# Last chunk of a scan by thirds with the expert table and loads issued inside it, and the second norm's statistics on ScalarE

## What was changed

- The statistics of the second norm (row sums, then squares about the mean, then the powers) move from VectorE to ScalarE for all chunks but the last, and ScalarE copies the logits out of PSUM for all chunks.
- Places in the order of steps change: out_proj's addition at n = 3, 4, normed rows and shift of chunk c + 2 at n = 3 and 2, the turn of the normed rows at n = 8, the end of the softplus at n = 15 between the second scan and dbu, the slots at n = 14, and the scatters and one DMA of GpSimd.
- In the last chunk the first table is computed at n = 3, and the rows and weights of the first four tiles are loaded within the chunk.
- In its step 14 GpSimd multiplies by thirds; in step 15 VectorE scans and multiplies by thirds, TensorE adds by thirds, and VectorE gates by thirds. The five filler matmuls (spin) are gone.
- From tile 8 on the second product of the blocks goes in turn to two PSUM banks, and is reported block by block.

```diff
-SCATTERS = {0: (0,), 4: (1, 2), 12: (3,), 13: (4, 5, 6), 14: (7,)}
+SCATTERS = {0: (0, 1), 9: (2,), 12: (3,), 13: (4,), 14: (5, 6, 7)}
+LAST_SCATTERS = {0: (0, 1), 2: (2, 3, 4), 11: (5,), 12: (6,), 13: (7,)}
...
+        def product(j, t):
+            if j >= FIRST and (blocks_to[j] + t) % 2:
+                return work0[:, 0:D]
+            return yp[:, 0:D] if j >= FIRST else yp[:, t * D:(t + 1) * D]
...
+                    if tiles and g > 3:              # sync engine, C rows of the last chunk
+                        if g == 4:
+                            sp.wait_ge(table_ready, 1)
+                            sp.wait_ge(hc_added, c * N + 1 + HS)
...
+                        load_rows(g - 4)
+                        load_weights(g - 4)
...
+            def post_row_sums(c):                    # ScalarE, at n == 5
...
+                for i, h in enumerate(normed_rows(c)):
+                    last = nc.scalar.activation(row[:, c % 2, i, 0:D], h, ACT.Copy, accum_out=post_sum[:, i:i + 1])
...
+                nc.scalar.mul(post_neg_mean[:, :], post_sum[:, :], -1.0 / D).then_inc(post_mean_done, 1)
+            def post_row_squares(c):                 # ScalarE, at n == 6
...
+                for i, h in enumerate(normed_rows(c)):
+                    last = nc.scalar.activation(row[:, c % 2, i, 0:D], h, ACT.Square, bias=post_neg_mean[:, i:i + 1],
+                                                accum_out=post_sum[:, i:i + 1])
...
+            def logits_out(c):                       # ScalarE, at n == 11
...
+                nc.scalar.activation(prob[:, 0, :, :].rearrange("p i e -> p (i e)"), work[k][:, 0:TPC * E], ACT.Copy)\
+                    .then_inc(soft_step, 1)
...
-                    if not more and n == N - 1:
-                        pe.wait_ge(dbu_ready, NCH * N + 1)
-                        spin(5, ident[:, :])
...
-                if j > 0:
+                if 0 < j <= FIRST:
                     pe.wait_ge(y_gated, blocks_to[j])
                 for t in range(blocks[j]):
+                    if j > FIRST:
+                        pe.wait_ge(y_gated, blocks_to[j] + t - 1)
...
+            def last_step():                         # VectorE
+                c, n = NCH - 1, N - 1
...
+                for m in range(MT):
+                    scan(c, n, m)
+                    dve.wait_ge(scanned, MT * (c * N + n + 1) + m + 1)
+                    nc.vector.tensor_tensor(hc[:, n % HS, m, :], hst[:, n % 2, m, :],
+                                            c_bc[:, n // CG % 2, n % CG, :], ALU.mult).then_inc(last_hc[1], 1)
+                dve.wait_ge(silu_done, 2 * c + 2)
+                for m in range(MT):
+                    dve.wait_ge(last_added, m + 1)
+                    last = nc.vector.tensor_tensor(yg[:, m, :], y_ps[:, m, :], gres[:, c % 2, m, :], ALU.mult)
+                last.then_inc(gated, 1)
...
+                    if more and n == N - 1:
+                        softplus_end(c + 1)
                     if n + 1 < N or more:
                         spread_b(c, n + 1)
+                    if not more and n == 3:
+                        first_table()
...
-                        if n in (4, 5):
-                            add_out(c - 1, n - 4)
-                        if n == 5:
-                            post_norm_first(c - 1)
+                        if n in (3, 4):
+                            add_out(c - 1, n - 3)
...
-                        if n == 14:
-                            softplus_end(c + 1)
-                    if begun and n == 15:
+                    if begun and n == 14:
                         find_slots(c - 1)
```

More of the change, by code:

```diff
@@ L77, in number_uses @@
                                 [(c + 2, u) for u in ("TA", "TB", "IN0", "IN1", "IN2", "CONV0", "CONV1")])
-        order += (after[:1] + before[:2] + after[1:7] + before[2:4] + after[7:] + before[4:5] + later[:5]
-                  + before[5:] + later[5:])
+        order += (after[:1] + before[:2] + after[1:6] + before[2:4] + after[6:7] + before[4:5] + after[7:]
+                  + later[:5] + before[5:] + later[5:])
     order = [(c, u) for c, u in order if 0 <= c < NCH]
@@ L168, in mamba_moe @@
         squares_done = sem("squares_done")
+        out_added = sem("out_added")
+        post_sums_done = sem("post_sums_done")
+        post_mean_done = sem("post_mean_done")
         pad_ready = sem("pad_ready")
@@ L306, in mamba_moe, with decay @@
             decay_sb = sb("decay_sb", [P, 2, CH], F32, mctx)
-            def decay(n, m):
+            def decay(c, n, m):
+                if c == NCH - 1 and n == N - 1 and m == MT - 1:
+                    return b_bc[:, :]
                 return decay_ps[:, m, :] if m < 2 else decay_sb[:, n % 2, :]
@@ L358, in mamba_moe @@
             hc_added = sem("hc_added")
+            last_hc = [sem(f"last_hc{k}") for k in range(2)]
+            last_added = sem("last_added")
             gated = sem("gated")
@@ L437, in _, with spread_c @@
                 sp.dma_start(dst, src).then_inc(weights_in, 16)
-            def spread_c(c, first=False):
+            def spread_c(c, first=False, tiles=False):
                 s = c % 2
@@ L453, in spread_c @@
                     sp.dma_start(c_bc[:, g % 2, :, :], src).then_inc(c_loaded[g % 2], 16)
+                    if tiles and g > 3:
+                        if g == 4:
+                            sp.wait_ge(table_ready, 1)
+                            sp.wait_ge(hc_added, c * N + 1 + HS)
+                            for k in range(2):
+                                sp.wait_ge(scattered[k], 16 * 2 * TPC * (FIRST_CHUNKS // 2))
+                            settle(sp, passed)
+                        load_rows(g - 4)
+                        load_weights(g - 4)
             def store_residual(c):
@@ L460, in store_residual @@
                 sp.dma_start(out[bass.ds(c * CH, CH), :].rearrange("(g p) d -> p g d", p=P), src)\
[L461 to L471, removed]
+                    .then_inc(stored if c < NCH - 1 else last_stored, 16)
             def load_rows(j):
@@ L493, in load_weights @@
                     .then_inc(w2_in[i], 16)
[L495 to L507, removed]
+            spread_c(0, first=True)
+            for c in range(1, NCH - 1):
+                spread_c(c)
+                store_residual(c - 1)
+            sp.wait_ge(pad_ready, 1)
+            sp.dma_start(lists[PAD_ROW:PAD_ROW + TS, :].rearrange("(i p) d -> p i d", p=P), pad[:, :, :])\
+                .then_inc(padded, 16)
+            spread_c(NCH - 1, tiles=True)
+            store_residual(NCH - 2)
             for j in range(4, NT):
+                if j == 5:
+                    store_residual(NCH - 1)
                 if j == FIRST - 1:
@@ L601, in scan_chunk @@
                         settle(pool, passed)
+                    if c == NCH - 1 and n == N - 2:
+                        pool.wait_ge(hc_added, q + 1)
+                        for m in range(MT):
+                            pool.wait_ge(scanned, MT * (q + 1) + m + 1)
+                            nc.gpsimd.tensor_tensor(hc[:, n % HS, m, :], hst[:, n % 2, m, :],
+                                                    c_bc[:, (n // CG) % 2, n % CG, :], ALU.mult)\
+                                .then_inc(last_hc[0], 1)
+                        break
                     pool.wait_ge(scanned, MT * (q + 2))
@@ L607, in scan_chunk @@
                     if c > 1:
-                        for k in SCATTERS.get(n, ()):
+                        for k in (LAST_SCATTERS if c == NCH - 1 else SCATTERS).get(n, ()):
                             scatter(c - 2, k)
@@ L845, in row_squares @@
                     .then_inc(pre_norm.rstd_done, 1)
-            def norm_power(w, k, turn):
-                act.wait_ge(w.var_ready, k + 1)
+            def post_row_sums(c):
+                act.wait_ge(out_added, 2 * c + 2)
+                if c > 1:
+                    act.wait_ge(scattered[c % 2], 16 * 2 * TPC * (c // 2))
+                settle(act, passed)
+                for i, h in enumerate(normed_rows(c)):
+                    last = nc.scalar.activation(row[:, c % 2, i, 0:D], h, ACT.Copy, accum_out=post_sum[:, i:i + 1])
+                last.then_inc(post_sums_done, 1)
+                act.wait_ge(post_sums_done, 2 * c + 1)
+                nc.scalar.mul(post_neg_mean[:, :], post_sum[:, :], -1.0 / D).then_inc(post_mean_done, 1)
+            def post_row_squares(c):
+                act.wait_ge(post_mean_done, c + 1)
+                settle(act, passed)
+                for i, h in enumerate(normed_rows(c)):
+                    last = nc.scalar.activation(row[:, c % 2, i, 0:D], h, ACT.Square, bias=post_neg_mean[:, i:i + 1],
+                                                accum_out=post_sum[:, i:i + 1])
+                last.then_inc(post_sums_done, 1)
+                act.wait_ge(post_sums_done, 2 * c + 2)
+                w = post_norm
```

(120 more changed lines are left out.)

85 lines of the change are left out of this document (28 added, 57 removed).

## The computation

```python
h = W[x]                                        # 4096 tokens x 192
# Mamba: layer norms, in_proj (192 -> 2*384), causal conv of 4 taps, silu, x_proj, softplus
h_t = exp(delta * A) * h_prev + delta * B * u   # 384 channels x 16 states, over time
y = sum_n(h_t * C) + u * D;  y = y * silu(res)
h = h + y @ out_proj.T
# experts: layer norms, router to 8 experts, the best 2 of each token
probs = softmax(tokens @ router_w); topw, topi = top_k(probs, 2); topw /= sum(topw)
hid = silu(tokens @ w1[e]);  out = sum_e gate[e] * (hid @ w2[e])
h = (residual) h_normed + out
```

## The kernel as it stood

| | |
|---|---|
| time before, median of 3 | 1198.72 us (1197.41 to 1203.25) |
| the profiled execution's own time | 1202.77 us |
| its span | 1200.6 us |
| busy: TensorE, VectorE, ScalarE, GpSimd | 1080.2, 839.2, 682.4, 683.1 us |
| granted TensorE clock, mean | 0.950 |
| VectorE busy in 440 to 535 us, inside the scans | 91.42 of 95 us |
| ScalarE, GpSimd busy there | 64.61, 63.20 us |
| TensorE busy in 850 to 1200 us, the expert part | 330.00 of 350 us, clock 0.98 |

### Profiler output for the unedited kernel

The page is one execution under the profiler, slowest core; times in us unless marked ns, Lnnn a source line. Parts: engine busy times, 40 slices in busy tenths (PEclk is TensorE's granted clock), DMA queues, the critical chain, the costliest instruction groups (busy, mean ns, idle before and its releaser), DMA issues.

```text
span 1200.6 us, 14239 instructions
## 1 busy us (share of the span) xinstructions
PE 1080.2 (90%) x4468; PEld 627.7 (52%) x4468; DVE 839.2 (70%) x1227; ACT 682.4 (57%) x1228; POOL 683.1 (57%) x335
## 2 busy tenths in 40 slices
PE   9988899999889889899889986867799999999995
PEld 3333343434434335344443432323598899998884
DVE  5599899899999999999989999999223111111110
ACT  3677657657956866775675593453353444444440
POOL 6667556556776666676667676667325333433333
PEclk9999899799989999989979998978899999999998
DMA  2111311311231141142123114111869877888872
GB/s 69 51 37 53 89 48 40 88 56 57 75 97 46 53 119 56 42 102 73 60 61 97 60 38 130 56 53 48 202 153 210 202 192 194 203 201 195 192 169 21
DMA packets 92683, 119.64 MB, mean 100 GB/s; under 512 B 9970, under 2 KB 81090, under 8 KB 92608
## 3 DMA queue, kind: packets, MB, share of 16 engines
q1 hardware_dynamic: 75616, 94.16, 27.6%
q0 software_dynamic: 16992, 24.58, 10.9%
HBM read 92.87 MB, written 17.95 MB: 92 GB/s over the span
## 4 chain that ended last, share of the span: by engine, by line
issue 38%; PE 30%; POOL 18%; DVE 5%; DMA 5%; SPq 2%; ACT 1%; POOLq 0%; DVEq 0%; ACTq 0%
PE hp L1283 11%; PE yp L1300 11%; POOL hc L604 11%; POOL lists L587 3%; DMA du<-sp_one 3%; DVE hst L1519 2%; PE tr L1261 2%; POOL h_all L580 2%; PE y_ps L1162 2%; DVE dbu L1534 1%; DMA xt<-lists 1%; PE work L1114 1%; PE work L1068 1%; PE work L1067 1%; PE work L1085 1%
## 5 line engine op out<-in xcount | busy, mean ns | idle before, releaser
L604 POOL TENSOR_TENSOR hc<-hst,c_bc 128x1536 f32<-128x1536 f32 x128 | 441.5, 3449 | 249.5 <-DVE hst L1519 247.3
L1162 PE MATMUL y_ps<-hc,ident 128*128 128x512 f32 x768 | 386.1, 642 | 5.2 <-POOL hc L604 5.2
L1162 PEld LDWEIGHTS y_ps<-hc,ident 128*128 128x128 f32 x768 | 150.7, 204 | 185.7 <-issue 176.8
L867 ACT ACTIVATE decay_ps<-delta,a_neg 128x512 f32<-128x512 f32 x256 | 170.1, 683 | 104.0 <-DVE hst L1519 103.5
L635 POOL DMA_INDIRECT out<-ys,token x72 | 111.8, 1553 | 202.3 <-DVE ys L1750 74.8
L1534 DVE TENSOR_TENSOR dbu<-du,b_bc 128x1536 f32<-128x1536 f32 x128 | 221.5, 1730 | 3.8 <-PE b_bc L1146 3.7
L1750 DVE TENSOR_SCALAR ys<-yp,gate_c 128x192 f32<-128x192 f32 x72 | 27.1, 414 | 274.1 <-PE yp L1300 274.1
L987 ACT ACTIVATE xp<-tr,affine 64x256 f32<-64x256 f32 (+3 forms) x160 | 77.5, 536 | 150.3 <-PE tr L1261 149.7
L1519 DVE TENSOR_TENSOR_SCAN hst<-decay_ps,h_last,dbu 128x512 f32<-128x512 f32 x128 | 155.8, 1259 | 1.9 <-ACT decay_ps L867 1.8
L1283 PE MATMUL hp<-xp,w_sb 64*128 64x256 f32 (+1 forms) x1440 | 152.4, 363 | 0.0
L1300 PE MATMUL yp<-w_sb,hid 128*128 128x192 f32 x864 | 151.0, 331 | 1.0 <-DVE ys L1750 1.0
(11 more groups left out here) (223 smaller groups left out, 1086.2 us busy)
## 6 DMA issues: line engine op xcount, KB each, us to landing
c_bc<-c_scratch SPq DMA_DIRECT2D x64, 512.0 KB, 3.7
w_sb<-w SPq DMA_DIRECT2D x40, 576.0 KB, 5.6
w_sb<-w SPq DMA_DIRECT2D x40, 288.0 KB, 4.0
w_sb<-w SPq DMA_DIRECT2D x40, 192.0 KB, 4.0
xt<-lists SPq DMA_DIRECT2D x32, 197.0 KB, 5.0
du<-sp_one POOLq DMA_DIRECT2D x7, 768.0 KB, 8.3
delta<-du POOLq DMA_DIRECT2D x7, 768.0 KB, 5.8
w_sb<-w SPq DMA_DIRECT2D x40, 96.0 KB, 4.0
```

The lines of the kernel that those rows point to most:

```text
L604: nc.gpsimd.tensor_tensor(hc[:, n % HS, :, :], hst[:, n % 2, :, :], c_bc[:, (n // CG) % 2, n % CG:n % CG + 1, :].broadcast_to([P, MT, CH]) ...
L867: nc.scalar.activation(decay(n, m), delta[:, s, m, :], ACT.Exp, scale=a_neg[:, m, n:n + 1]).then_inc(decay_ready, 1)
L1162: mm = nc.tensor.matmul(y_ps[:, m, :], ident[:, :], hc[:, n % HS, m, :], start=False, stop=(n == N - 1))
```

## Forecast, written ahead of the run

The prediction took VectorE to set the pace until about 850 us, with TensorE nearly always busy afterwards. Its terms, 7 + 7 + 5 + 3 - 2 = 20 us off 1198.7, gave 1178.5 us, between 1167 and 1190 us.

## On the chip

The edit cost 12.9% of the run time.

The changed kernel took 1353.62 us (median of 4 runs, 1351.57 to 1358.2), the kernel before 1198.07 us beside it: a ratio of 1.129, 95% interval 1.125 to 1.133. It is 156 us slower. The profiled span is 1351.4 us against 1200.6.

A forecast was written before the change was run, and what follows sets the result against it.

The forecast's parts named there:

- VectorE sets the pace: Scans until about 850 us: VectorE is busy over nine tenths, so what leaves it in a chunk shortens that chunk.
- ScalarE takes on some 4.3 us a chunk: Each chunk: ScalarE gets some 4.3 us more work but has slack; 1 us in all taken off the gain.
- worst case: Chunks: ScalarE's added 4.3 us delay scans; chunk 3.2 us longer, 13 us saved at end, 1208 us; slower 0.04.
- The softplus' end is held while GpSimd multiplies: Softplus' end, after two scans: VectorE held for the some 1.2 us left of GpSimd's product, 8 us over seven chunks.
- The statistics and logits give 2.3 us in each chunk: Second norm's statistics (1.85 us) and logits copy (about 0.5 us) leave VectorE: 2.3 us in each of seven chunks, 16 us.
- By thirds and without filler: End of the last chunk: thirds and no filler matmuls make the last gating end about 7 us earlier.
- Early loads: After the scans: early loads remove the 5.04 us for which TensorE waited for rows of the third tile.
- the two banks: After the scans, with TensorE nearly always busy: two banks give about 1 us.
- the early end: End of the kernel: gating the last tile's first block early gives 2 us.
- A lower clock after the filler is gone: After the filler matmuls are removed: a lower clock costs perhaps 2 us.

## Review

### Why the prediction was wrong

The prediction was 1178.5 us, between 1167 and 1190, and 0.88 on faster; the kernel took 1353.6. (Its own sum, 1198.7 less 20, gives 1178.7; nothing hangs on that.) **The main cause is that five reads of TensorE's results (out_proj's addition, the turned rows, the third delta tile, the logits and the ranks) were moved from two steps behind their products to one step behind them.** With four of these places, all but the logits, put into the kernel before and nothing else changed, the time was 1331.2 us instead of 1199.0; with all five put back in the changed kernel it was 1195.7 instead of 1353.6. Each engine carried out its instructions in order here. Ahead of its products of step n TensorE waits in b_bc, the spread row of B, until VectorE's dbu in step n + 1 has read the last one; a read placed right behind that dbu waits for b_bc and the products, at n = 4 in one chunk for 3.74 us. That holds up the scan or the decay behind the read, and so VectorE's next dbu, and with it the next b_bc and the next products; GpSimd only follows the scans. A step of scans and dbu takes VectorE about 5 us, so one step later the products are mostly there: with the reads put back, VectorE waited 4.7 us in all for out_proj, in place of 64.0. The Trainium skill, page "PSUM — Partial Sum Buffer", section "Engine vs sequencer instructions", says that the queues of ScalarE, VectorE and GpSimd are strictly first in, first out, and that TensorE's matmuls start and end in program order. The trace agrees: a scan whose decay was ready at 553.29 us began at 559.62 us, behind an addition that waited 5.36 us.

The steps one by one:

- "VectorE sets the pace, so what leaves it shortens the chunk." This is the step that failed. It holds only while VectorE doesn't wait, and the prediction took the busy share of the kernel before and carried it over to another order. VectorE's busy time fell by 4.6 us, and its waits for decays, out_proj and ranks rose from 9 to 187 us. The list of changed places was in the diff; the prediction priced the work moved and not the distance between a product and its reader.
- "ScalarE takes on some 4.3 us a chunk, but has slack; I take off 1 us in all." As to the work this was right: ScalarE's busy time rose by 27.5 us, 3.9 a chunk for seven, and with the reads at two steps and the softplus in its old place, and ScalarE doing the statistics, the time was 1174.7 us. The prediction's worst case, 1208 us, named ScalarE's work as what could come late. It was the wrong suspect, and it was far too small: 9 us against 156.
- "The softplus' end is held while GpSimd multiplies: 8 us over seven chunks." The hold was there. In the kernel after the sum into delta took a median of 2.85 us, against 1.76 us in the kernel before, 1.1 us each and 7.6 us for seven. The Trainium skill, page "SBUF — State Buffer", section "SBUF: two separate sides", tells of a port pair that VectorE with two SBUF inputs and a GpSimd operation that reads SBUF share, and says that the one that starts first locks it for its whole instruction. These rows agree: the held sum ended 1.63 us after the product, nearly its own 1.76 us. But where the reads stood at two steps there was no hold at all, all seven sums took 1.76 us, and the same place cost 21 us (1195.7 against 1174.7) in another way: VectorE waited 23.1 us for the transfer that brings one of the sum's inputs, in place of 6.5. GpSimd issues it a step later there, at n = 13, and the sum comes only two scans into n = 15. Which of these two moves brings the wait was not tried.

The hold, from the timeline of the kernel after, where the sum starts while the product runs:

```profile
521.38 3.41 POOL L632 TENSOR_TENSOR hc<-hst,c_bc 128x1536 f32<-128x1536 f32 x1 [5.64 <-DVE hst L1622]
...
523.57 2.85 DVE L1490 TENSOR_TENSOR delta<-delta,sp_ln 128x1536 f32<-128x1536 f32 x1
```

The product ends at 524.79 us; the sum, begun at 523.57, runs to 526.42, 1.63 us beyond it.

- "The statistics and logits give 2.3 us in each chunk." Right in size, ScalarE's share of the cost included: with reads and softplus in their old places the six periods from first to seventh gating took 578.4 us (162.1 to 740.5), against 593.3 before, 2.5 us each.
- "By thirds and without filler the last gating ends 7 us earlier." Right: from the gating of the seventh chunk to the end of the last gating it took 89.4 us in the kernel with the reads at two steps, against 95.8, 6.4 us less. In the changed kernel itself it was 3.2 us more than before; its last chunk has early reads too, and the kernel with the 6.4 us differs from it by the places alone.
- "Early loads take away the 5.04 us wait, and the two banks and the early end give 3 us." Right in sum: the expert part became 8.0 us shorter in the changed kernel (350.6 to 342.6), and TensorE's waits for rows there fell from 6.7 us (longest 5.0) to 0.2 us. How the rest divides between the banks and the early end was not tried.
- "A lower clock after the filler is gone costs 2 us." Not behind the gating, where the first twelve products of out_proj took 2.22 us in both kernels (from 850.00 us before and 1008.83 us after), but ahead of it:

```profile
1002.52 5.53 PE L1238 MATMUL y_ps<-hc,ident 128*128 128x512 f32 x8 [1.95 <-POOL hc L626]
```

These last sums by thirds ran, from 1003 to 1006 us, at a granted clock of 0.51, after a pause of 1.95 us; the sums behind the filler in the kernel before ran at 1.00 (845 to 848 us). With the reads at two steps and no filler the clock was 1.00 there too (841 to 850 us). What the lower clock cost in the changed kernel was not measured.

So most terms of the sum were sound in size. Without its 8 us for the softplus the sum gives 28 us off, and the kernel with the reads and the softplus in their old places was 24 us faster than the kernel before (1174.7 against 1199.0 us). That the full sum of 20 us off comes so near to this kernel is luck in part: in the changed kernel, for which it was made, the softplus' place cost 8 us by the hold and, once the reads were put back, 21 us by a wait. The sum had no term for the places of the reads themselves.

### What to carry to other kernels

When engines pass results around a loop of steps, count for every read how many steps it stands behind its producer, before and after the change, and do it for the engine that runs ahead too: here ScalarE works a step ahead of VectorE. Then ask what the producer itself waits for: here it was an operation of the reader, in the very step of the read, so the products could not come before the read was due; the one addition that did not wait had other work between. Ask also what stands behind the read in the same queue; if it is the operation that drives the loop, a wait of 5 us is paid by every engine. Work taken off the busiest engine is worth its time only if the order that comes with it keeps those distances: here 2.3 us a chunk were freed, and the new order cost 25.

### What the runs showed of the hardware

The waits also cost TensorE clock. In the six chunk periods its mean granted clock, between its levels of 1.2 and 2.4 GHz (0.5 and 1.0), fell from 0.95 to 0.84, where it paused longer ahead of its products, and the same 1400 matmuls kept it busy for 598.0 us in place of 533.4. The two sets of twelve products in the first timeline show it: at n = 3, without a pause, they took 2.11 us at a granted clock of 1.00 (556 to 559 us), and at n = 4, after a pause of 3.32 us, 3.42 us at a mean of 0.62 (564.8 to 568.4 us). So a late read can make the products of the next one slower, and a part of each wait feeds itself; how much of the 64.6 us lies on the path that sets the time was not measured.
